# Normalising one batch ahead of a cross-attention stage instead of all four

## The edit

Only batch 0's two tiles are normalised and transposed in the first stage. The other six tiles' statistics stand in VectorE's slot 0, their centring on ScalarE in slot 1, their transposes on TensorE in slots 2 to 4 and the copies out of PSUM on ScalarE in slots 3 to 5. The matmul of the bias table stands in slot 3, its copy in slot 4. The splitting of the first context set moves into the cross stage, the context is loaded in halves there, and the order of the loads changes. The products with w1 move to slots 12 to 19 of the last batch. All shown functions are parts of the two stages; lines left out declare buffers and semaphores.

```diff
             @block.sync
             def _(sp):
...
+                sp.dma_start(g.x[:, first, :], tokens[:, first, :]).then_inc(x_in, 16)
+                sp.dma_start(g.rawT[0][:, :, 0:HALF], dram["ctxT"][0][:, :, 0:HALF]).then_inc(g.T_first, 16)
                 sp.dma_start(g.wcol[:, :, :], dram["wcol"]).then_inc(g.wcol_in, 16)
+                sp.dma_start(g.rawT[0][:, :, HALF:SET], dram["ctxT"][0][:, :, HALF:SET]).then_inc(g.T_in[0], 16)
+                sp.dma_start(g.x[:, IT:TT, :], tokens[:, IT:TT, :]).then_inc(g.x_in, 16)
+                sp.dma_start(g.rawN[0][:, :, :], dram["ctxN"][0]).then_inc(g.N_in[0], 16)
+                sp.dma_start(g.onehot[:, :], dram["onehot"]).then_inc(g.oh_in, 16)
+                sp.dma_start(g.rel[:, :], dram["rel_emb"]).then_inc(g.oh_in, 16)
+                sp.dma_start(g.rawT[1][:, :, :], dram["ctxT"][1]).then_inc(g.T_in[1], 16)
+                sp.dma_start(g.rawN[1][:, :, :], dram["ctxN"][1]).then_inc(g.N_in[1], 16)
...
             @block.vector
             def _(dve):
-                for t in range(TT):
-                    if t % 4 == 0:
-                        dve.wait_ge(x_in[t // 4], 16)
-                    dve.bn_stats(stats[:, t, :], g.x[:, t, :]).then_inc(stats_ok, 1)
+                dve.wait_ge(x_in, 16)
+                for t in range(IT):
+                    dve.bn_stats(g.stats[:, t, :], g.x[:, t, :]).then_inc(stats_ok, 1)
...
-                for t in range(TT):
-                    dve.tensor_scalar(g.e[:, t, :], g.x[:, t, :], mv[:, t, 0:1], rstd[:, t:t + 1],
+                for t in range(IT):
+                    dve.tensor_scalar(g.e[:, t, :], g.x[:, t, :], g.mv[:, t, 0:1], g.rstd[:, t:t + 1],
                                       ALU.subtract, ALU.mult).then_inc(e_ok, 1)
-                low_of_first_set(dve, 1)
...
             @block.scalar
             def _(act):
-                act.wait_ge(g.T_in[0], 16)
-                for half in range(2):
-                    cols = slice(half * HALF, (half + 1) * HALF)
-                    act.activation(g.cT[0][0][:, :, cols], g.rawT[0][:, :, cols], ACT.Copy).then_inc(g.cTh_ok, 1)
-                act.wait_ge(table_done, 1)
-
-                act.mul(g.table[:, :], pB[0:H, :], DH ** 0.5).then_inc(g.table_ok, 1)
-                for b in range(B):
-                    act.wait_ge(turned, b + 1)
-                    act.activation(g.eT[:, b, :, :], pT[b][:, :, :], ACT.Copy).then_inc(eT_ok, 1)
+                act.wait_ge(turned, 1)
+                act.activation(g.eT[:, 0, :, :], pT[:, :, :], ACT.Copy).then_inc(eT_ok, 1)
...
             @block.tensor
             def _(pe):
+                def turn_e(b):
+
+                    if b > IT:
+                        pe.wait_ge(s["eT_ok"], b - IT)
+                    pe.wait_ge(s["e_ok"], IT * b)
+                    for kt in range(KT):
+                        for it in range(IT):
+                            mm = pe.transpose(pO[(b - 1) % 2][:, kt * N + it * P:kt * N + (it + 1) * P],
+                                              g.e[:, b * IT + it, kt * P:(kt + 1) * P], g.ident[:, :])
+                    mm.then_inc(s["e_turned"], 1)
+
+                def bias_rows():
+
+                    pe.wait_ge(g.oh_in, 32)
+                    pe.matmul(pT[1][0:H, :, :].rearrange("p a c -> p (a c)"), g.rel, g.onehot,
+                              start=True, stop=True).then_inc(s["table_done"], 1)
+
                 def slot(b, k, last_batch):
+                    if k == 5:
+                        pe.wait_ge(s["eT_ok"], B - 1)
+                        pe.wait_ge(g.table_ok, 1)
...
                         mm.then_inc(s["scored"], 1)
+                    if 2 <= k <= B:
+                        turn_e(k - 1)
+                    if k == 3:
+                        bias_rows()
                 passes(slot)(pe)
...
             def _(act):
+                def centre(t):
+
+                    act.wait_ge(s["off_ok"], 1)
+                    act.activation(g.e[:, t, :], g.x[:, t, :], ACT.Identity, bias=off[:, t:t + 1],
+                                   scale=g.rstd[:, t:t + 1]).then_inc(s["e_ok"], 1)
+
+                def take_eT(b):
+                    act.wait_ge(s["e_turned"], b)
+                    act.activation(g.eT[:, b, :, :], pO[(b - 1) % 2][:, :].rearrange("p (k n) -> p k n", k=KT),
+                                   ACT.Copy).then_inc(s["eT_ok"], 1)
...
                 def slot(b, k, last_batch):
+                    if k == 1:
+                        for t in range(IT, TT):
+                            centre(t)
+                    if 3 <= k <= B:
+                        take_eT(k - 2)
+                    if k == 4:
+                        act.wait_ge(s["table_done"], 1)
+                        act.mul(g.table[:, :], pT[1][0:H, :, :].rearrange("p a c -> p (a c)"), DH ** 0.5).then_inc(g.table_ok, 1)
+                    if k == 5:
+                        take_eT(B - 1)
...
+                act.wait_ge(g.T_first, 16)
+                high_of_T(0, 0, 0, True)
                 high_of_q(0, 0)
+                high_of_T(0, 0, 1, True)
                 passes(slot)(act)
...
+                low_of_T(0, 0, 0)
+                pool.wait_ge(g.half_ok, 1)
+                pool.wait_ge(s["var_ok"], 1)
+                pool.tensor_tensor(g.rstd[:, rest], g.var[:, rest], g.neghalf[:, rest], ALU.pow).then_inc(s["rstd_ok"], 1)
+                pool.wait_ge(s["cTl_ok"], 2)
                 with pool.Fori(0, B - 1) as b:
                     sets(b, False)
...
+                def statistics():
+
+                    dve.wait_ge(g.x_in, 16)
+                    for t in range(IT, TT):
+                        dve.bn_stats(g.stats[:, t, :], g.x[:, t, :]).then_inc(s["stats_ok"], 1)
+                    for t in range(IT, TT):
+                        dve.wait_ge(s["stats_ok"], t - IT + 1)
+                        dve.bn_aggr(g.mv[:, t, :], g.stats[:, t, :]).then_inc(s["mv_ok"], 1)
+                    dve.wait_ge(s["mv_ok"], TT - IT)
+                    dve.tensor_scalar(g.var[:, rest], g.mv[:, rest, 1], EPS, None, ALU.add).then_inc(s["var_ok"], 1)
+                    dve.wait_ge(s["rstd_ok"], 1)
+                    dve.scalar_tensor_tensor(out=off[:, rest], in0=g.mv[:, rest, 0], scalar=-1.0, in1=g.rstd[:, rest],
+                                             op0=ALU.mult, op1=ALU.mult).then_inc(s["off_ok"], 1)
+
+                def along_w1(t):
+
+                    if t == 0:
+                        dve.wait_ge(g.row_in, 32)
+                    if t > 1:
+                        dve.wait_ge(s["ew1_ok"], t - 1)
+                    dve.tensor_tensor_reduce(junk[:, t % 2, :], g.e[:, t, :], g.w1row[:, :], 1.0, 0.0, ALU.mult, ALU.add,
+                                             g.ew1[:, t:t + 1]).then_inc(s["ew1_ok"], 1)
+
                 def slot(b, k, last_batch):
+                    if k == 0:
+                        statistics()
...
+                    if last_batch and SLOTS - 4 <= k < SLOTS + 4:
+                        along_w1(k - (SLOTS - 4))
...
-                dve.wait_ge(g.row_in, 32)
-                for t in range(TT):
-                    dve.tensor_tensor_reduce(junk[:, t % 2, :], g.e[:, t, :], g.w1row[:, :], 1.0, 0.0, ALU.mult, ALU.add,
-                                             g.ew1[:, t:t + 1]).then_inc(s["ew1_ok"], 1)
-                    if t:
-                        dve.wait_ge(s["ew1_ok"], t)
+                dve.wait_ge(s["cTh_ok"], 2)
+                dve.wait_ge(s["cTl_ok"], 1)
+                dve.tensor_tensor(cT[0][1][:, :, HALF:SET], rawT[0][:, :, HALF:SET], cT[0][0][:, :, HALF:SET].bitcast(F32),
+                                  ALU.subtract).then_inc(s["cTl_ok"], 1)
                 passes(slot)(dve)
```

More of the change, by code:

```diff
@@ L85, in stage_norm1 @@
         m = Mem(nc, ctx, "norm1")
[L86 to L96, removed]
-        rstd_ok, e_ok, turned, eT_ok = (m.sem(n) for n in ("rstd_ok", "e_ok", "turned", "eT_ok"))
-        def low_of_first_set(eng, half):
-            eng.wait_ge(g.cTh_ok, half + 1)
-            cols = slice(half * HALF, (half + 1) * HALF)
-            eng.tensor_tensor(g.cT[0][1][:, :, cols], g.rawT[0][:, :, cols], g.cT[0][0][:, :, cols].bitcast(F32),
-                              ALU.subtract).then_inc(g.cTl_ok, 1)
+        pT = m.psum("pT", [P, KT, N])
+        x_in, ident_ok, stats_ok, mv_ok, var_ok = (m.sem(n) for n in ("x_in", "ident_ok", "stats_ok", "mv_ok", "var_ok"))
+        rstd_ok, e_ok, turned, eT_ok = (m.sem(n) for n in ("rstd_ok", "e_ok", "turned", "eT_ok"))
+        first = slice(0, IT)
         with nc.Block() as block:
@@ L108, in _ @@
             def _(sp):
[L109 to L114, removed]
-                sp.dma_start(g.wcol[:, :, :], dram["wcol"]).then_inc(g.wcol_in, 16)
+                tokens = dram["x"].rearrange("b (t p) d -> p (b t) d", p=P)
+                sp.dma_start(g.x[:, first, :], tokens[:, first, :]).then_inc(x_in, 16)
```

(59 more changed lines are left out.)

## The computation

```python
def _L0_xattn_ref(encoder_hc, decoder_hq, w_sim, b_sim, W_qv, b_qv):
    d = encoder_hc.shape[-1]
    w1, w2, w3 = (w_sim[:d], w_sim[d:2 * d], w_sim[2 * d:])
    Sim = (encoder_hc @ w1)[:, :, None] + (decoder_hq @ w2)[:, None, :] + jnp.einsum('bid,bjd->bij', encoder_hc * w3, decoder_hq) + b_sim[0]
    A = jax.nn.softmax(Sim, axis=2)
    hq_hat = jnp.einsum('bij,bjd->bid', A, decoder_hq)
    Batt = jax.nn.softmax(jnp.max(Sim, axis=2), axis=1)
    ...

x = x + _L0_xattn_ref(_layernorm(x, axis=-1), ctx_1024, ...)   # x: 4 x 256 x 256, ctx_1024: 4 x 4096 x 256
x = x + _L0_attn_ref(_layernorm(x, axis=-1), ...)              # adds rel_emb[bucket] to the scores
x = x + _L0_ffn_ref(_layernorm(x, axis=-1), ...)
```

## Where the time went without the edit

| | before |
|---|---|
| median of 3 runs | 742.13 us (741.77 to 743.72) |
| span of the profiled execution | 737.9 us |
| PE busy | 612.5 us (83%) |
| PEld busy | 535.0 us (73%) |
| DVE busy | 468.6 us (63%) |
| ACT busy | 388.4 us (53%) |
| POOL busy | 358.5 us (49%) |
| bias table store, issue to landing | 47.0 us |
| products with w1 on DVE (L458), x8 | 9.4 us, 1234 ns each |

### Profiler output for the unedited kernel

The page is one execution under the profiler, slowest core; times in us unless marked ns, Lnnn a source line. Parts: engine busy times, 40 slices in busy tenths (PEclk is TensorE's granted clock), DMA queues, the critical chain, the costliest instruction groups (busy, mean ns, idle before and its releaser), DMA issues. The chain is left out here.

```text
span 737.9 us, 12360 instructions
## 1 busy us (share of the span) xinstructions
PE 612.5 (83%) x4078; PEld 535.0 (73%) x4078; DVE 468.6 (63%) x1101; ACT 388.4 (53%) x752; POOL 358.5 (49%) x280
## 2 busy tenths in 40 slices
PE   3799988988998856749899999996697699899970
PEld 1598967876897756738678888875694598799960
DVE  5746485577558436752489999998458588433333
ACT  3466644654663513222489999987314406166620
POOL 2677655674775323322244455533175274235545
PEclk9899999999999985969999999999898999999995
DMA  8253432241537870002111111201334012436435
GB/s 295 71 214 120 202 135 114 114 155 72 223 118 179 100 109 21 1 8 85 58 37 37 36 36 36 78 1 58 121 146 171 1 58 92 149 97 227 157 112 149
DMA packets 28870, 77.34 MB, mean 105 GB/s; under 512 B 3776, under 2 KB 15744, under 8 KB 23968
## 3 DMA queue, kind: packets, MB, share of 16 engines
q1 hardware_dynamic: 27296, 72.66, 30.9%
q0 software_dynamic: 1536, 4.20, 2.1%
HBM read 60.92 MB, written 15.93 MB: 104 GB/s over the span
## 5 line engine op out<-in xcount | busy, mean ns | idle before, releaser
L352 POOL TENSOR_TENSOR cross_cNl<-sets_rawN,cross_cNh 128x1024 fp32r<-128x1024 f32 x32 | 77.2, 2414 | 48.0 <-ACT cross_cNh L303 47.6
L427 DVE TENSOR_TENSOR cross_ptl<-cross_pT,cross_pth 128x512 fp32r<-128x512 f32 x64 | 44.1, 690 | 85.8 <-ACT cross_pth L317 85.6
L345 POOL TENSOR_TENSOR sets_cTl<-sets_rawT,sets_cTh 128x1024 fp32r<-128x1024 f32 x30 | 72.8, 2427 | 48.1 <-ACT sets_cTh L296 47.7
L77 PE MATMUL cross_pO<-cross_cNh,cross_pth 128*128 128x256 f32 x256 | 79.1, 309 | 11.4 <-DVE cross_ptl L427 11.4
L1001 POOL TENSOR_SCALAR all_lent<-all_lent,heads_recip 128x256 f32<-128x256 f32 x90 | 46.2, 527 | 79.9 <-DVE heads_recip L1040 79.9
L330 ACT ACTIVATE cross_prob<-cross_pS,cross_negmax 128x1024 f32<-128x1024 f32 x32 | 35.7, 1115 | 85.0 <-DVE cross_negmax L442 83.3
L79 PE MATMUL cross_pO<-cross_cNh,cross_ptl 128*128 128x256 f32 x256 | 73.6, 288 | 0.0
L78 PE MATMUL cross_pO<-cross_cNl,cross_pth 128*128 128x256 f32 x256 | 73.6, 287 | 0.0
L954 ACT ACTIVATE all_lent<-all_lent,heads_negmax 128x256 f32<-128x256 f32 x128 | 63.2, 498 | 0.1
L77 PEld LDWEIGHTS cross_pO<-cross_cNh,cross_pth 128*128 128x128 f32 x256 | 49.6, 194 | 14.7 <-DVE cross_ptl L427 13.1
L77 PE MATMUL cross_pS<-sets_cTh,cross_qh 128*128 128x512 f32 x128 | 53.4, 417 | 5.8 <-DVE cross_ql L383 5.8
(11 more groups left out here) (300 smaller groups left out, 1998.9 us busy)
## 6 DMA issues: line engine op xcount, KB each, us to landing
sets_rawT<-ctxT SPq DMA_DIRECT2D x16, 1024.0 KB, 6.6
sets_rawN<-ctxN SPq DMA_DIRECT2D x16, 1024.0 KB, 4.9
bias_table<-cr_table SPq DMA_DIRECT2D x1, 4096.0 KB, 47.0
at_room<-fc SPq DMA_DIRECT2D x8, 512.0 KB, 4.0
exp_down_raw<-fc SPq DMA_DIRECT2D x8, 512.0 KB, 5.1
heads_bias<-bias_table SPq DMA_DIRECT2D x8, 384.0 KB, 3.3
places<-out_zeros SPq DMA_DIRECT2D x8, 320.0 KB, 8.3
all_x<-Wqk SPq DMA_DIRECT2D x8, 256.0 KB, 3.2
```

The source lines that it names most:

```text
L77: pe.matmul(out, lhs[0], rhs[0], start=start, stop=False)
L345: pool.tensor_tensor(cT[i][1][:, :, cols], rawT[i][:, :, cols], cT[i][0][:, :, cols].bitcast(F32), ALU.subtract).then_inc(s["cTl_ok"], 1)
L352: pool.tensor_tensor(cN[i][1][:, rows, :], rawN[i][:, rows, :], cN[i][0][:, rows, :].bitcast(F32), ALU.subtract).then_inc(s["cNl_ok"], 1)
L427: dve.tensor_tensor(pt[u % 2][1][:, :, :], pT[u % 2][:, :, :], pt[u % 2][0][:, :, :].bitcast(F32), ALU.subtract).then_inc(s["ptl_ok"], 1)
```

## Forecast, written ahead of the run

A latency chain was taken to bound the kernel until about 34 us, then PE; slot 5 at 32.0 against 34.3 us made the sum 2.3 us, forecasting 739.8 us, 8 in 10 between 736.3 and 742.9.

## Timing with the edit

The kernel needs nearly the same time, 0.31% more.

| | before | after |
|---|---|---|
| median of 20 runs each | 741.95 us (738.63 to 743.72) | 743.90 us (740.42 to 747.51) |
| ratio to before | | 1.0031, 95% interval 1.0019 to 1.0043 |
| span of the profiled execution | 737.9 us | 741.8 us |
| DVE busy | 468.6 us | 463.0 us |
| ACT busy | 388.4 us | 390.8 us |

The kernel became slower by 2.0 us (743.90 - 741.95). A run's time lies 1.7 us above its span (743.48 and 741.8 us in the changed kernel's profiled run), so the profiled execution of the kernel before, with its 737.9 us, was one of its quick ones, by estimate 2.3 us under the median. The first lines answer to the earlier trace rows: the timeline of the changed kernel, from 3 to 33 us, with start, duration, engine, line, operation and the idle time before it.

What follows compares the result with a forecast made beforehand.

Steps and rivals of the forecast that it cites:

- The first stage: Start of the kernel: stage ends near 9.3 us, 7.5 us sooner; first exponential near 24 us, 6 us earlier.
- The start of slot 5: PE's slot 5, which waits for the third transposed copy, starts at 32.0 against 34.3 us.
- What the lead was worth: From slot 5 on: PE's earlier entry shifts everything behind it, bias table store included; the sum is 2.3 us.
- the bad case: First stage: small DVE operation behind second power loses 2.4 us to POOL's subtraction; slow PE clock, slot 5 2 us late, 744.3 us.
- The products with w1: Moved from the first stage (9.4 us) to the end of the last batch, they hide under the 47 us store.

## Afterwards

### Why the gain did not come

**The first stage: near, and partly by luck.** The prediction held that one batch instead of four would end the first stage near 9.3 us and bring the first exponential from 29.89 us to about 24 us. The stage ended at 8.05 us, with the next stage's first work at 9.54 us, and the exponential started at 23.89 us. Two things that the prediction did not have nearly cancel: the stage was 1.25 us quicker than forecast, and behind it VectorE's low part of the queries took 2.43 us instead of the 0.69 us of the kernel before, since it started 0.47 us behind a subtraction of GpSimd.

**The start of slot 5: right.** The prediction put TensorE's entry into its full stretch, slot 5 of the pipeline, at 32.0 us against 34.3 us, since it waits there for the third copy of transposed tokens. It started at 31.75 us. ScalarE makes that copy behind the second exponential.

**What the lead was worth: the step that failed.** The sum carried those 2.3 us to the end and gave the time that slot 5 itself takes no term. A start is not a lead, though. The kernel before runs that slot in 3.25 us at the full clock, since it has paid its half clock in the slot ahead, 31.15 to 34.30 us. The changed kernel stands idle for 4.14 us right in front of slot 5, and the same 23 matmuls take 5.64 us at a granted clock of 0.54 (a share of 2.4 GHz), close to the lower of the two levels, 1.2 GHz. The term that stood at nothing measured 2.39 us (5.64 - 3.25). 2.55 us of lead shrink to 0.16 us at slot 6, and the table store is issued at 225.32 us against 225.30. The prediction had named the slow clock, but only as a part of the bad case. That the array starts slow after rest and is released by work is stated by the Trainium skill (TensorE: Matmul & The Clock Gate, "What's actually happening"); the windows of both kernels agree, 0.56 behind 4.51 us of rest before and 0.54 behind 4.14 us after. In two other traces of programs with the change, 2.55 us of rest stood in front of slot 5, and it took 4.85 and 4.87 us.

**The main cause of the lost gain, shown.** The gain is lost to the place of one copy: ScalarE makes the copy that slot 5 waits for behind an exponential that only slot 6 needs. With that copy moved ahead of this second exponential, TensorE waits 0.69 us instead of 4.15 and runs slot 5 at the full clock in 3.32 us; the changed kernel then leads the kernel before by 4.86 us at 46 us and still by 4.66 us at the end of the cross stage, and takes 739.58 us where the kernel before takes 741.84 and the changed kernel 743.57. The slow clock falls on slot 4 there (3.57 us at 0.55 instead of 2.50 us at 1.00), so slot 5 is spared partly because the slot ahead has paid, as in the kernel before. Neither the loop nor its loads take the lead back. The other direction says the same: with the new list of loads alone the kernel before entered the slot 6.0 us late, stored the table 6.02 us late, and took 749.33 us against 741.68. Single traces show such leads to no better than 1.5 us: one trace of the kernel before with only a wait added in the expert stage went from 0.36 us behind at 46 us to 1.16 us ahead at the table store, at a granted clock of 1.00 from 100 to 225 us where the kernel before has 0.97 and 0.98.

**The products with w1: right.** At the end of the last batch they cost nothing that counts: the last step of the join starts at 270.37 us instead of 269.36, but the next stage starts at 272.84 instead of 272.72 us, both times behind the bias table's landing, 47 us after its issue.

**The bad case: near, but not the cause.** The small VectorE operation behind the second power was to lose 2.4 us to GpSimd's next subtraction, and the time to be 744.3 us. In the changed kernel it went first by 0.06 us and took 0.17 us. With the old list of loads in the changed kernel it came behind and took 2.32 us, and that kernel took 744.87 us. The measured 743.90 us lies near the forecast of this case for another reason.

**The 2 us more: the place partly known, the cause open.** The lost lead explains why the kernel is not faster; it does not explain why it is 2.0 us slower. Up to 272 us the two traces are 0.12 us apart, and what makes the changed kernel slower comes behind, where no line was changed. The prediction had no term for it. It comes back in the two other programs with the change and without a wait in the expert stage, with the leads counted from one trace each: with the copy moved early 2.40 us of the 4.66 us of lead are lost behind the cross stage, and with the old list of loads the changed kernel is 1.47 us late there and 3.19 us late at the end (744.87 - 741.68).

One part is steady in the traces: from the first gather of the last stage to the end the kernels without the change took 24.3, 24.4 and 24.5 us in three traces, those with it 25.4 to 26.2 us in five, 1.3 us more on average. It does not come from the list of loads, since with the new list alone the kernel before kept its 24.35 us and with the old list the changed kernel its 25.4 us. In the three traces without the change the slowest of the last eight gathers is the fifth (4.2 to 4.4 us from its issue to the addition that uses it), in the five with it the slowest is one of the last two (3.8 to 5.0 us), where nothing hides it. What in the program moves it was not tried.

The other part is the choice of the experts. In the first trace of the changed kernel VectorE's addition of the expert bias came 0.17 us behind GpSimd's subtractions instead of 0.05 us ahead of them, and 2.0 us were lost by the next matmuls of the picks. In three of the four traces with the change this addition was slow (1.20, 1.13 and 0.64 us) and the stage took 67.5 to 68.0 us; in a second trace of the changed kernel it took 0.23 us and the stage 65.42 us, but 2.1 us were lost in the stage behind the cross stage; in two traces without the change it took 0.22 us and the stage 65.6 and 66.3 us. With a wait that keeps GpSimd away until the choice is made, the kernel before took 738.99 and the changed kernel 739.33 us. This favours the meeting as a cause, but the intervals of these two times would still hold the whole 2 us, so it is not shown.

### What to carry to other kernels

When work ahead of a pipeline is shortened, follow the gain to the first slot after which the limiting engine is never idle, and compare when that slot ends, not when it begins: an idle stretch just ahead of it was paid twice here, once as the wait (4.14 us) and once as the slow clock behind it (2.39 us). On an engine that serves the limiting one, put what that engine waits for next ahead of what it needs later; here one 0.6 us copy, needed for slot 5, stood behind an exponential needed for slot 6, and that was worth 4 us (743.57 to 739.58). A difference of 0.3% between two programs can arise in stages that the change leaves alone, and two traces of one program differed by 2 us in a stage, so time stage by stage in more than one trace before a change is blamed for it or cleared.

### What the runs showed of the hardware

- An operation of six columns can take as long as another engine's large one: the same VectorE operation on 128x6 values took 0.17 us when it started 0.06 us ahead of GpSimd's subtraction of 128x1024 values and 2.32 us when it started 0.07 us behind it. The operation waits for GpSimd's power, and the subtraction stands right behind the power in GpSimd's order. With the old list of loads nothing else holds the subtraction and it goes first. With the new list it also waits for ScalarE's rounding of a later load, and in four traces it started 0.06, 0.19, 0.26 and 0.35 us behind the small operation. The two programs differ in their list of loads alone, and the first exponential and TensorE's slot 5 both moved by 2.20 us with it (23.89 to 26.09, 31.75 to 33.95).
- A wait of one line in front of GpSimd's subtractions of the expert stage, which removes that engine from VectorE's way, made the kernel before faster by 0.45% (ratio 0.9955, 0.9939 to 0.9970), more than the whole change was forecast to bring. Three steps of VectorE's chain that took 1.18, 0.75 and 0.72 us took 0.19, 0.23 and 0.23 us with it.
- Slot 5 of the changed program took 5.64, 5.77 and 4.87 us in three traces of the same instructions up to there, at granted clocks of 0.54, 0.53 and 0.65, so its lead at slot 6 over the kernel before was 0.16, 0.13 and 1.91 us. In the third trace slot 4 was slow as well (0.53 from 24.00 to 27.60 us, where the other two have 1.00) and the rest in front of slot 5 was 2.55 us instead of 4.14 and 4.12: where the slow stretches fall moves from execution to execution.
